# One language-model tower on one core: the first softmax split between VectorE and ScalarE

### What does this kernel compute?

```python
q = x @ Wq + bq
k = x @ Wk + bk
v = x @ Wv + bv
scores = jnp.einsum('d,bijd->bij', attn_scale, jnp.tanh(q[:, :, None, :] + k[:, None, :, :]))
weights = jax.nn.softmax(scores, axis=-1)
attn = jnp.einsum('bij,bjd->bid', weights, v)
attn = attn @ Wo + bo
x = layer_norm(x + attn, g1, beta1)
...
return layer_norm(x + y, g2, beta2)
```

### Which lines change?

VectorE, after taking the negated row maxima of a group, adds them to the scores and writes the result to SBUF. ScalarE takes one exponential of the whole group (128x384) in place, where it took four with the maximum as bias and the row sum accumulated. VectorE sums the rows before the reciprocal. TensorE's unit 0 waits for the subtraction instead of the exponentials. The slots of some twenty stages are moved by one to four, and four of the eleven units that GpSimd sums are others.

```diff
--- before.py
+++ after.py
@@ -37,7 +37,7 @@
 R = N // 4
 RING = 8
 UT = 4 * GT
-POOL_UNITS = (2, 3, 5, 9, 11, 13, 17, 18, 20, 22, 23)
+POOL_UNITS = (2, 3, 5, 8, 10, 13, 17, 18, 20, 21, 22)
 DVE_UNITS = tuple(r for r in range(R) if r not in POOL_UNITS)
 NP, NV = len(POOL_UNITS), len(DVE_UNITS)
 EPS_TOK, EPS_LN = 1e-6, 1e-5
@@ -53,7 +53,7 @@
 
 PE_AT = {"xT": -21,
          "qk": -18,
-         "v": -13,
+         "v": -15,
          "p1T": 27,
          "aT": 28,
          "wo": 32,
@@ -66,31 +66,31 @@
          "v2": 57,
          "s2": (61, 63, 67, 71),
          "p2T": (66, 68, 73, 75),
-         "pv": 77,
+         "pv": 76,
          "spread": 78,
          "o": 83,
          "xfT": 87,
          "lg": 89,
-         "rank": 93}
+         "rank": 97}
 ACT_AT = {"xT": -19,
           "qk": -17,
-          "v": -11,
-          "exp1": 25,
+          "v": -13,
+          "exp1": 26,
           "aT": 30,
           "x1T": 38,
-          "relu": (40, 42),
+          "relu": (39, 42),
           "hnT": 56,
           "q2k2": 58,
           "v2": 61,
-          "exp2": (66, 67, 72, 76),
-          "p2T": (70, 72, 75, 77),
+          "exp2": (66, 67, 71, 76),
+          "p2T": (69, 71, 75, 77),
           "aU": 78,
           "xfT": 90,
           "row": 91,
-          "gexp": 95,
+          "gexp": 92,
           "pT": 29}
 DVE_AT = {"x0": -21,
-          "nmax": 27,
+          "nmax": 26,
           "rs1": 28,
           "r1": 36,
           "n1": 39,
@@ -98,26 +98,26 @@
           "stats1": 49,
           "n2": 53,
           "stats2": 54,
-          "hn": 56,
+          "hn": 57,
           "mean": (38, 50, 55, 89),
-          "shift": (67, 69, 74, 76),
+          "shift": (67, 68, 73, 76),
           "invert": 79,
           "a2T": 82,
           "h2": 87,
           "xf": 91,
           "router": 95,
-          "place": 99}
+          "place": 101}
 POOL_AT = {"gather": -23,
-           "bo": -8,
-           "p1n": 30,
+           "bo": -10,
+           "p1n": 29,
            "rsqrt0": 41,
            "rsqrt1": 51,
-           "h": 56,
-           "rsqrt2": 60,
+           "h": 57,
+           "rsqrt2": 58,
            "kx": 65,
            "rsqrt3": 91,
-           "lzero": 95,
-           "scatter": 109}
+           "lzero": 94,
+           "scatter": 108}
 
 EDGE_AT = {"chunk": (4, 7, 10, 13, 16, 19, 31, 34), "last": 35, "gather": 37, "rows": 40, "rows_out": 45,
            "product": 43, "parts": 48, "turn": 46, "spread": 51}
@@ -330,7 +330,7 @@
         names = """ld_a ld_b ld_rows ld_tok ld_edge ld_ebw ld_keys ld_attr key_out ld_moe
             consts tok_ok tok_g_ok x0_ok xT_ps xT_ok q_ps q_ok k_ps k_ok v_ps v_ok x0b_ok
             qp_ok sum_dve sum_pool tanh_ok unit_used
-            nmax_ok exp1_ok rs1_ok p1n_ok p1T_ps pT_ok aT_ps aT_ok wo_ps r1_ok n1_ok n1T_ps x1T_ok
+            nmax_ok p1_ok sum1_ok exp1_ok rs1_ok p1n_ok p1T_ps pT_ok aT_ps aT_ok wo_ps r1_ok n1_ok n1T_ps x1T_ok
             f1_ps hT_ok f2_ps r2T_ok r2_ps n2_ok n2g_ok h_ok hn_ok hnT_ps hnT_ok
             q2_ps q2_ok k2_ps k2_ok v2_ps v2_ok kx_ok s2_ps nm2_ok p2_ok e2_ok p2T_ps p2T_ok pv_ps
             rd2_ok a2T_ok aU_ok spread_ps sel_ok ob_ps ob_ok o_ps h2_ok row_ok xf_ok xfT_ps xfT_ok lg_ps lg_ok chosen lzero_ok gexp_ok ginv_ok
@@ -605,10 +605,8 @@
                             act.wait_ge(S["sum_dve"], NV * w + DVE_UNITS.index(r) + 1)
                         act.activation(ring[:, r % RING, :], ring[:, r % RING, :], ACT.Tanh).then_inc(S["tanh_ok"], 1)
                     for g, gp, gt in due(t, p, r, ACT_AT["exp1"]):
-                        act.wait_ge(S["nmax_ok"], g + 1)
-                        for bb in range(GB):
-                            act.activation(p1[:, bb, :], cols(SC, bb), ACT.Exp, bias=nmax[:, bb:bb + 1],
-                                           accum_out=sum1[:, bb:bb + 1]).then_inc(S["exp1_ok"], 1)
+                        act.wait_ge(S["p1_ok"], g + 1)
+                        act.activation(p1[:, :, :], p1[:, :, :], ACT.Exp).then_inc(S["exp1_ok"], 1)
                     for g, gp, gt in due(t, p, r, ACT_AT["pT"]):
                         act.wait_ge(S["p1T_ps"], g + 1)
                         act.activation(pT[:, :, :].rearrange("p b (c r) -> p b c r", c=4),
@@ -713,7 +711,7 @@
                 for r in range(R):
                     if units:
                         if r == 0 and not (isinstance(w, int) and w == 0):
-                            pe.wait_ge(S["exp1_ok"], GB * w)
+                            pe.wait_ge(S["p1_ok"], w)
                         pe.wait_ge(S["tanh_ok"], R * w + r + 1)
                         for c in range(4):
                             ins = pe.matmul(SC[32 * c:32 * c + 32, 0:GT], scale_win[:, 31 - r:63 - r],
@@ -1110,8 +1108,16 @@
                         dve.wait_ge(S["unit_used"], R * g + R)
                         dve.tensor_reduce(nmax[:, :], feat(SC).rearrange("p (b j) -> p b j", b=GB), AX_X, ALU.max,
                                           negate=True).then_inc(S["nmax_ok"], 1)
+                        dve.wait_ge(S["nmax_ok"], g + 1)
+                        if not (peeled(g) and g == 0):
+                            dve.wait_ge(S["p1n_ok"], g)
+                        dve.tensor_tensor(p1[:, :, :], feat(SC).rearrange("p (b j) -> p b j", b=GB),
+                                          nmax[:, :].unsqueeze(2).to_broadcast([128, GB, N]), ALU.add)\
+                            .then_inc(S["p1_ok"], 1)
                     for g, gp, gt in due(t, p, r, DVE_AT["rs1"]):
-                        dve.wait_ge(S["exp1_ok"], GB * g + GB)
+                        dve.wait_ge(S["exp1_ok"], g + 1)
+                        dve.tensor_reduce(sum1[:, :], p1[:, :, :], AX_X, ALU.add).then_inc(S["sum1_ok"], 1)
+                        dve.wait_ge(S["sum1_ok"], g + 1)
                         dve.reciprocal(rs1[:, :], sum1[:, :]).then_inc(S["rs1_ok"], 1)
                     for g, gp, gt in due(t, p, r, DVE_AT["r1"]):
                         dve.wait_ge(S["wo_ps"], g + 1)
```

### What does the profiler show before the change?

The page is one execution under the profiler, slowest core; times in us unless marked ns, Lnnn a source line. Parts: engine busy times, 40 slices in busy tenths (PEclk is TensorE's granted clock), DMA queues, the critical chain, the costliest instruction groups (busy, mean ns, idle before and its releaser), DMA issues.

```text
span 1138.3 us, 25245 instructions
## 1 busy us (share of the span) xinstructions
PE 947.1 (83%) x8894; PEld 544.8 (48%) x8895; DVE 881.5 (77%) x1760; ACT 850.5 (75%) x1170; POOL 878.9 (77%) x641
## 2 busy tenths in 40 slices
PE   1767698998898898989898989898989877469996
PEld 1123334453545354545454444445444555369995
DVE  3996887989898988888888889888988564435553
ACT  1898698989797979797979898989889433035553
POOL 6887797999999999998999999989988532234443
PEclk9888899999999999998999999989999986579998
DMA  5110000000000000000000000000000500123331
GB/s 157 56 36 7 2 8 1 8 15 8 15 8 15 9 16 9 16 8 15 9 15 8 15 10 15 9 15 9 15 2 15 163 12 19 31 85 92 93 90 34
DMA packets 23269, 33.12 MB, mean 29 GB/s; under 512 B 4992, under 2 KB 16770, under 8 KB 23174
## 3 DMA queue, kind: packets, MB, share of 16 engines
q1 hardware_dynamic: 15766, 17.51, 5.3%
q0 software_dynamic: 7408, 14.23, 4.8%
HBM read 20.09 MB, written 12.16 MB: 28 GB/s over the span
## 4 chain that ended last, share of the span: by engine, by line
POOL 38%; issue 19%; PE 18%; DVE 13%; ACT 5%; DVEq 3%; DMA 2%; POOLq 1%; SPq 0%
POOL ring L488 21%; PE bank L719 5%; POOL sorted_rows L564 3%; POOL emb_in L505 3%; DVE ring L1087 3%; ACT ring L606 3%; POOL rstd L476 3%; POOL kx L536 2%; DVEq L1256 2%; POOL n2g L513 1%; PE bank L801 1%; PE rb_banks L859 1%; DVE ytmp L1264 1%; DVE w1b L1258 1%; POOL x0b L548 1%
## 5 line engine op out<-in xcount | busy, mean ns | idle before, releaser
L606 ACT ACTIVATE ring<-ring 128x1536 f32<-128x1536 f32 x384 | 555.4, 1484 | 10.5 <-DVE ring L1087 9.9
L488 POOL TENSOR_TENSOR ring<-kS,qS 128x1536 f32<-128x1536 f32 x176 | 487.7, 2788 | 10.3 <-PE bank L719 9.9
L719 PE MATMUL bank<-ring,scale_win 128*32 128x384 f32 x3072 | 325.0, 520 | 49.2 <-ACT p L610 31.0
L1087 DVE TENSOR_TENSOR ring<-kS,bank 128x1536 f32<-128x1536 f32 x208 | 360.4, 1738 | 3.3
L719 PEld LDWEIGHTS bank<-ring,scale_win 128*32 128x32 f32 x3072 | 73.0, 111 | 165.8 <-issue 75.6
L689 ACT ACTIVATE hbT<-bank,pack_b_sb 128x128 f32<-128x128 f32 x224 | 64.0, 368 | 75.5 <-PE bank L951 71.6
L580 POOL DMA_INDIRECT out<-yout,rin x56 | 55.3, 987 | 74.8 <-DVE yout L1267 71.9
L564 POOL DMA_INDIRECT sorted_rows<-row,posu x64 | 61.6, 962 | 38.4 <-issue 20.7
L505 POOL DMA_INDIRECT emb_in<-emb,tok_g x64 | 61.1, 955 | 28.6 <-POOL tok_g L502 13.9
L476 POOL TENSOR_TENSOR rstd<-ve,mhalf 96x4 f32<-96x4 f32 x64 | 66.4, 1037 | 5.3
L1157 DVE TENSOR_REDUCE nm<-s_banks 96x8 f32<-96x768 f32 x64 | 59.8, 935 | 7.0 <-PE s_banks L848 7.0
(11 more groups left out here) (204 smaller groups left out, 1604.7 us busy)
## 6 DMA issues: line engine op xcount, KB each, us to landing
rin<-sorted_rows SPq DMA_DIRECT2D x56, 129.0 KB, 2.1
edge_buf<-edge_keys SPq DMA_DIRECT2D x8, 384.0 KB, 3.1
ring<-w1m SPq DMA_DIRECT2D x1, 2048.0 KB, 8.6
ring<-w2m SPq DMA_DIRECT2D x8, 256.0 KB, 6.9
sorted_rows<-padrow POOLq DMA_DIRECT2D x1, 1032.0 KB, 12.5
emb_in<-emb,tok_g POOLq DMA_INDIRECT x64, 3.0
sorted_rows<-row,posu POOLq DMA_INDIRECT x64, 2.5
pack_b_sb<-pack_b SPq DMA_DIRECT2D x1, 969.5 KB, 7.6
```

Source lines behind the costliest of these rows:

```text
L488: pool.tensor_tensor(ring[:, r % RING, :].rearrange("p (c b j) -> p c b j", c=4, b=GB), kS[p][:, :].rearrange("p (b j) -> p b j", b=GB).un ...
L606: act.activation(ring[:, r % RING, :], ring[:, r % RING, :], ACT.Tanh).then_inc(S["tanh_ok"], 1)
L719: ins = pe.matmul(SC[32 * c:32 * c + 32, 0:GT], scale_win[:, 31 - r:63 - r], ring[:, r % RING, c * GT:(c + 1) * GT], start=(r == 0), stop= ...
L1087: dve.tensor_tensor(ring[:, r % RING, :].rearrange("p (c b j) -> p c b j", c=4, b=GB), kS[p][:, :].rearrange("p (b j) -> p b j", b=GB).uns ...
```

### How fast was the old version?

| quantity | value |
|---|---|
| median of 3 runs | 1138.53 us (1137.97 to 1143.35) |
| profiled execution, its own time | 1140.65 us |
| span of the profile | 1138.3 us |
| mean granted TensorE clock | 0.925 of full |
| busy TensorE / VectorE / ScalarE / GpSimd | 947.1 / 881.5 / 850.5 / 878.9 us |

### What happened to the run time?

The edit cost 2.1% of the run time.

The changed kernel takes 1166.04 us (median of 4 runs, 1155.93 to 1168.27) against 1139.24 us before (4 runs, 1137.97 to 1143.35); the ratio is 1.0212, 95% interval 1.0144 to 1.0280. The profiled execution took 1168.27 us, its span is 1166.4 us and the mean granted clock 0.908.

A forecast was written before the change was run, and what follows sets the result against it. GpSimd's unreduced work bounds the gain: 11.6 us of true waits from 200 to 800 us, 16 us over 15 groups. Half, 8 us, was taken, moved stages and drain as nothing: 1130.5 us, range 1116 to 1145.

The forecast's parts named there:

- the change's own place: Group boundary, from VectorE's row maxima of the score bank through ScalarE's exponentials to TensorE's next scores; waits of 31.0 us in 15 groups.
- free some 1.5 us earlier: Score bank at each group boundary: free about 1.1 us after TensorE's last score unit, some 1.5 us earlier than before.
- VectorE's addition: VectorE in each group: gains a subtraction and a row sum, about 1.1 us a group.
- the engine that sets the group: GpSimd, busy 550.5 of 600 us from 200 to 800 us; its work is not reduced, so it limits the gain.
- the moved stages and the drain: Stages given new slots, and the drain: counted as nothing in the forecast time.
- The gain of 8 us: Whole kernel: half of the 16 us ceiling taken as gain; faster by over 0.5% given 0.56.
- a ceiling of 16 us: GpSimd's true waits, about 11.6 us from 200 to 800 us, 1.05 us a group, 16 us over 15 groups.
- VectorE becoming what the rings wait for: VectorE, busy 88% from 200 to 800 us, holds up the rings: 16 times 1.1 us added, 1156 us; slower 0.19.

### Why was the prediction wrong?

The forecast was 1130.5 us, some 8 us faster than before; the changed kernel took 1166.04 us, 26.8 us slower.

What was forecast for the change's own place came true. The score bank was to be free some 1.5 us earlier in each group, and it is free earlier: TensorE's matmuls stand 6.0 us for the softmax over the whole run where they stood 31.0 us. VectorE's addition was put at 1.1 us a group and is 1.11 us (558 ns and 0.55 us). GpSimd was named as the engine that sets the group, and its work as unchanged; it is 878.5 us against 878.9 us.

The step that failed first of all is the last of the sum: "the moved stages and the drain I count as nothing". The new slots and units alone, with the old softmax, made the kernel 1.5% slower (1158.51 us), more than the whole gain that was hoped for. What lies behind the last maximum, the drain and the experts' blocks, took 257.7 us in the profiled execution, where it had taken 252.1 us; no run shows why.

The gain of 8 us failed too. It was half of a ceiling of 16 us, and the ceiling took 11.6 us of GpSimd's idle time from 200 to 800 us as waits. The waits for other engines that the trace lists there come to 3.4 us. And with the softmax split but every slot and unit as before, TensorE's wait for the softmax fell from 19.0 to 6.4 us in the same stretch, yet the kernel took 1148.98 us, 1.0% more than before.

From GpSimd being busy or issuing nearly all the time the prediction drew only a ceiling for the gain. The same fact works the other way: when one engine paces every group, a wait that it is made to take lengthens the group, and a changed order of its work can make it wait. It was made to: its waits for other engines from 200 to 800 us rose from 3.4 to 16.9 us.

The main cause of the loss is that changed sequence on GpSimd: it accounts for 14.4 of the 26.8 us. The diff puts the sum of unit 8 ahead of stage h, which scales and shifts the second layer norm's result (by taking units 8 and 10 in place of 9 and 11, and by h's new slot), and it puts the scatter ahead of unit 13. With these two put back, everything else of the change kept, the kernel took 1151.60 instead of 1166.04 us, and ten middle groups 554.1 us, against 562.4 us changed and 554.5 us before. The wait of 0.62 to 0.65 us for the row variances behind h, which ten groups from 200 to 800 us had, was gone, and GpSimd's waits fell from 16.9 to 10.6 us, of which 6.1 us are one wait that stands in the changed kernel as well, with 5.4 us. Of the gain, 8.3 us lie in the ten middle groups and 6.2 us in the last two. h alone put back gave 1157.33 us, so the scatter's place is needed too. How the late scatter's neighbour, the sum of unit 13, carries the delay on was not isolated. Nor was the share of TensorE's clock: five of the ten middle groups had a mean of 0.91 to 0.94 in the changed kernel, two before, three with the sequence back. It is not the whole: the groups at 0.97 or more took 55.9 us changed, 55.2 us before and 55.1 us with the sequence back.

A second, separate part lies in the first group: a product of 96x8 elements on VectorE took 6.18 us instead of 0.23 us, because it met two sums of GpSimd. With that stage's small tiles in PSUM the first group took 47.9 instead of 55.4 us, and the median was 1157.05 us. The two parts, 14.4 and 9.0 us, would come to 23.4 of the 26.8 us lost if they added; but the second of them is not resolved by its interval, they were not run together, and in both runs the last two groups grew shorter (by 6.2 and 9.6 us), which may be one effect counted twice.

A slower kernel had been given a chance of 0.19, and the stated way to it was VectorE becoming what the rings wait for, by 16 times 1.1 us. The sign of it is there: ScalarE waits 21.3 us for VectorE's sums from 200 to 800 us, where it waited 1.5 us. These lines are from the changed kernel's waits (waiter, releaser, total, times, longest), and the last one from the kernel with GpSimd's sequence put back:

```profile
DVE n L1131 <- POOL rstd L476: 28.2, 11, 3.4
...
ACT ring L606 <- DVE ring L1085: 21.3, 14, 3.3
```

```profile
ACT ring L606 <- DVE ring L1085: 1.7, 4, 0.5
```

So the added work is not by itself the reason: with GpSimd's sequence back the same work is done, ScalarE's wait is gone and the middle groups are as short as before. It takes the new slots of the other engines for that. With the old slots and GpSimd's old sequence the split lengthened the ten middle groups from 554.5 to 563.5 us (1148.98 us in all), for reasons that two further runs did not settle: the second layer norm one slot earlier on VectorE took GpSimd's wait for it away and gave it back at another operation (1151.96 us), and keeping TensorE busy with matmuls of zero weights evened out its clock without a change of the time (1149.22 us).

### What carries over to other kernels?

A table of slots is not read slot by slot: write down, for each engine, the sequence of work that it gives, before and after, and look first at the engine that is busy or issuing all the time. There a swap of two neighbours costs nothing in work and can cost a wait in every group. A slack worked out from that engine's idle time bounds what can be gained, not what can be lost; and not all idle time is waiting, so the list of its waits is the place to read the slack.

### What did the runs show of the hardware?

Small operations of VectorE on SBUF can take many times their time beside GpSimd. The cast of 96x4 elements took 165 to 2877 ns in the changed kernel and 157 to 158 ns with its source in PSUM; the product with hit 6.18 us, and 0.23 us from PSUM. Such stalls count as busy time on the page: VectorE's layer norm hn took 48.3 us in the kernel before and 24.5 us in the changed one, for the same 64 instructions; the longest took 2.81 and 3.58 us, the median one 333 and 334 ns. The Trainium skill, "SBUF — State Buffer", section "Who interferes with whom", states that VectorE's copies, casts and tensor_scalar in a two-port mode, and its operations with two SBUF inputs, share a port pair with GpSimd (those with two SBUF inputs only against an instruction of GpSimd that reads SBUF), that whichever issues first blocks the other for its whole instruction, and that a reduction does not contend. The traces agree: in the changed kernel the reduction that makes posf, right ahead of the cast, took 181 to 184 ns in all 16 groups. A stall can last longer than one instruction of GpSimd: with GpSimd's sequence put back the product began at 109.18 us, inside the first of two sums (together 109.05 to 114.58 us), did not get its turn between them and ended at 114.62 us. A gather is another matter: in the changed kernel the product began during one (108.24 to 109.16 us) and was not done before the two sums, but in the kernel before it began during one too (at 110.36 us, the gather from 109.59 to 110.52 us) and took 0.23 us. That such stalls look large and may cost little is shown as well: 35.6 us less of them in the place stage did not change the time beyond its interval.

TensorE's granted clock fell to half (1.2 GHz of 2.4) for a part of most groups in these kernels, and with the softmax split and all slots as before a group with a longer such part took longer: 57.61 us at a mean clock of 0.91, where TensorE had stood idle for 3.2 us ahead of the transposes of x0 and the clock was at 0.50 from 399.5 to 409.0 us, and 55.40 us at 0.97 in the group after it, where it had stood 2.0 us and the clock was at 0.50 from 457.2 to 460.2 us. That the idle time alone makes the difference in time is not shown: with most of it filled the clock was even in the ten middle groups and these were 5.5 us shorter, but the kernel's time was the same.
